# Decayed attention and experts: another order of scores, subtractions and expert passes

### What does this kernel compute?

```python
# L1_attn: 16 heads of 8 features, on each block of 128 rows
scores = einsum('bhqd,bhkd->bhqk', q, k) * SCALE
decay  = exp(-0.1 * abs(pos[:, None] - pos[None, :]))
esc    = einsum('bhqd,bhkd->bhqk', eq, ek) * SCALE * decay
attn   = softmax(scores + 0.5 * esc, axis=-1)
sup    = einsum('bhsd,hod->bhso', v, mix_w) + mix_b
mixed  = v + 0.3 * a * cos(p) * sup + 0.3 * a * sin(p) * roll(sup, 1, axis=-1)
ctx    = einsum('bhqk,bhkd->bhqd', attn, mixed)
out    = layernorm(hs + ctx @ Wo.T + bo)
# L1_ffn: the expert of the largest affinity, scaled by alpha
for e in range(8):
    h   = relu(xln @ w1[e] + b1[e])
    ffn = ffn + onehot[:, e:e+1] * (h @ w2[e] + b2[e])
out = x + alpha * ffn
```

### What does the change do?

In iteration k TensorE now issues the decayed scores of pair k+1 and right behind them the scores of pair k, ahead of both turns: consecutive pairs lie on opposite 64 rows. VectorE sums pair k, then decays pair k+1, then takes the maxima of pair k; what it does for the second group and for the finished blocks comes after the maxima. GpSimd subtracts first in pair 0, 1 and 6 and mixes afterwards. The first group's mix products (`g_sup`) move into the end of the cross-attention, the decayed projections come before the plain ones, and the second group's are all in iteration 3. The experts become one loop of 16 passes: the hidden pass of the second half's first expert stands ahead of the first half's last output pass, and its input is made two passes ahead.

```diff
         def l1a_pe(pe):
...
-            g_sup_pe(pe, 0)
+            g_turn_out_pe(pe, 1)
             for k in range(PAIRS + 1):
+                if k + 1 < PAIRS:
+                    e_scores_pe(pe, k + 1)
+                if 0 < k < PAIRS:
+                    s_scores_pe(pe, k)
                 if k > 0:
                     turn_p_pe(pe, 2 * k - 2)
-                if k + 1 < PAIRS:
-                    e_scores_pe(pe, k + 1)
                 if k == 0:
-                    g_turn_out_pe(pe, 1)
+                    g_out_pe(pe, 1)
...
                 if k > 0:
                     turn_p_pe(pe, 2 * k - 1)
-                if k + 1 < PAIRS:
-                    s_scores_pe(pe, k + 1)
-                if k == 0:
-                    g_out_pe(pe, 1)
...
-                if k == 2:
-                    for i_ in range(4):
-                        g_project_pe(pe, 1, i_)
                 if k == 3:
                     g_values_turned_pe(pe, 1)
+                    g_project_pe(pe, 1, "eq")
+                    g_project_pe(pe, 1, "ek")
+                    g_amp_pe(pe, 1)
+                    g_project_pe(pe, 1, "q")
+                    g_project_pe(pe, 1, "k")
                     g_values_pe(pe, 1)
-                    g_amp_pe(pe, 1)
...
         def l1a_act(act):
...
-                if k == 5:
+                if k == 6:
                     g_sin_act(act, 1)
...
         def l1a_dve(v):
+            decays_dve(v, 0)
+            g_sup_dve(v, 0)
             g_angles_dve(v, 0)
             for k in range(PAIRS):
-                decays_dve(v, k)
-                if k == 5:
-                    g_angles_dve(v, 1)
-                if k == 0:
-                    g_sup_dve(v, 0)
-                if k == 1:
-                    g_new_dve(v, 1)
-                if k == 3:
-                    g_queries_dve(v, 1)
-                    g_keys_dve(v, 1)
...
                 sums_dve(v, k)
                 if k == 0:
                     g_coefs_dve(v, 0)
-                if k == 5:
-                    g_coefs_dve(v, 1)
+                if k + 1 < PAIRS:
+                    decays_dve(v, k + 1)
                 maxima_dve(v, k)
-                if k == 1:
+                if k == 0:
+                    g_new_dve(v, 1)
+                if k == 2:
                     g_norm_dve(v, 1)
                 if k == 3:
                     t_norm_dve(v, 0)
+                    g_equeries_dve(v, 1)
+                    g_logits_dve(v, 1)
+                    g_queries_dve(v, 1)
+                    g_keys_dve(v, 1)
+                    g_values_dve(v, 1)
...
         def l1a_pool(g):
...
-            g_biases_pool(g, 0)
             for k in range(PAIRS):
-                if k == 0:
-                    g_mix_pool(g, 0)
-                if k == 1:
-                    g_root_pool(g, 1)
...
                 subtracts_pool(g, k)
-                if k == 2:
-                    g_biases_pool(g, 1)
-                if k == 5:
+                if k == 0:
+                    g_mix_pool(g, 0)
+                if k == 1:
+                    g_biases_pool(g, 0)
+                    g_root_pool(g, 1)
+                if k == 6:
                     g_mix_pool(g, 1)
...
         def l1f_pe(pe):
-            for f in range(2):
-                for e in range(NE):
-                    hidden_pe(pe, f, e)
-                    if e > 0:
-                        output_pe(pe, f, e - 1)
...
-                output_pe(pe, f, NE - 1)
+            for i_ in range(2 * NE):
+                f, e = i_ // NE, i_ % NE
+                hidden_pe(pe, f, e)
+                if i_ > 0:
+                    output_pe(pe, (i_ - 1) // NE, (i_ - 1) % NE)
...
+            output_pe(pe, 1, NE - 1)
...
         def l1f_dve(v):
...
+                if i_ == NE:
                     d_gate_turned_dve(v, 1)
                     d_bias_dve(v, 1)
...
+                if i_ + 2 < 2 * NE:
+                    expert_in_dve(v, (i_ + 2) // NE, (i_ + 2) % NE)
```

More of the change, by code:

```diff
@@ L76, in build @@
             "f_pool": [("f_ln_rstd", 1), ("f_before", 2), ("q_ln_rstd", 1), ("x1_bo", 1)],
-            "g_pe": [("g_ot", 1), ("g_y", 1), ("g_xt", 1), ("g_proj", 4), ("g_vt", 1), ("g_vn", 1), ("g_amp", 1),
-                     ("g_sup", 2)],
+            "g_pe": [("g_ot", 1), ("g_y", 1), ("g_xt", 1), ("g_vt", 1), ("eq", 1), ("ek", 1), ("g_amp", 1), ("q", 1),
+                     ("k", 1), ("g_vn", 1), ("g_sup", 2)],
             "g_act": [("g_oT", 1), ("g_xT", 1), ("g_v2T", 1), ("g_th", 2), ("g_abs", 1), ("g_sinp", 1), ("g_cosp", 1)],
[L80 to L84, removed]
+            "g_dve": [("g_x3", 1), ("g_ve", 1), ("g_eq", 1), ("g_z", 1), ("g_q", 1), ("g_kx", 4), ("g_vb", 1), ("g_s1", 1),
+                      ("g_s2", 1), ("g_amp3", 1), ("g_arg", 1), ("g_csin", 1), ("g_ccos", 1)],
+            "g_pool": [("g_rstd", 1), ("g_t2", 1), ("g_t1", 1), ("g_t3", 1), ("g_mixed", 1), ("g_shift", 1),
+                       ("g_xbo", 1)],
             "t_pe": [("t_ot", 1), ("t_o2t", 1), ("t_proj", 1)],
@@ L1102, in build @@
         o_T = tE[:, 0:512]
-        TAIL_STEPS = [("g_ot", 116), ("g_y", 117), ("g_xt", 121), ("q", 122), ("eq", 123), ("k", 124), ("ek", 125),
-                      ("g_vt", 126), ("g_vn", 126), ("g_amp", 127)]
+        TAIL_STEPS = [("g_ot", 116), ("g_y", 117), ("g_xt", 121), ("g_vt", 122), ("eq", 122), ("ek", 123), ("g_amp", 123),
+                      ("q", 124), ("k", 125), ("g_vn", 126), ("g_sup0", 127), ("g_sup1", 127)]
         TAIL_AT = dict(TAIL_STEPS)
@@ L1162, in ring_free_pe @@
                     pe.wait_ge(sem(RELEASE[kind_]), 2 * j_ + 2 if kind_ == "max" else j_ + 1)
-        TAIL_READ = {"g_ot": ("g_oT", 1), "g_y": ("g_x3", 1), "g_xt": ("g_xT", 1), "q": ("g_q", 1), "eq": ("g_eq", 1),
+        TAIL_READ = {"g_sup0": ("g_s1", 1), "g_sup1": ("g_s2", 1), "g_ot": ("g_oT", 1), "g_y": ("g_x3", 1), "g_xt": ("g_xT", 1), "q": ("g_q", 1), "eq": ("g_eq", 1),
                      "k": ("g_kx", 4), "g_vt": ("g_v2T", 1), "g_vn": ("g_vb", 1), "g_amp": ("g_z", 1)}
@@ L1353, in tail_pe @@
                 g_turn_pe(pe, 0)
-            for i_, kind in enumerate(PROJ):
-                if N == TAIL_AT[kind]:
-                    g_project_pe(pe, 0, i_)
             if N == TAIL_AT["g_vt"]:
                 g_values_turned_pe(pe, 0)
+            if N == TAIL_AT["eq"]:
+                g_project_pe(pe, 0, "eq")
+            if N == TAIL_AT["ek"]:
+                g_project_pe(pe, 0, "ek")
+            if N == TAIL_AT["g_amp"]:
+                g_amp_pe(pe, 0)
+            if N == TAIL_AT["q"]:
+                g_project_pe(pe, 0, "q")
+            if N == TAIL_AT["k"]:
+                g_project_pe(pe, 0, "k")
             if N == TAIL_AT["g_vn"]:
                 g_values_pe(pe, 0)
-            if N == TAIL_AT["g_amp"]:
-                g_amp_pe(pe, 0)
+            if N == TAIL_AT["g_sup0"]:
+                g_sup_pe(pe, 0)
         def x1_pe(pe):
@@ L1557, in x1_dve @@
                 if N == TAIL_AT["eq"]:
-                    g_queries_dve(v, 0)
-                if N == TAIL_AT["k"]:
-                    g_keys_dve(v, 0)
+                    g_equeries_dve(v, 0)
                 if N == TAIL_AT["ek"]:
@@ L1563, in x1_dve @@
                 if N == TAIL_AT["g_amp"]:
+                    g_logits_dve(v, 0)
+                if N == TAIL_AT["k"]:
+                    g_queries_dve(v, 0)
+                    g_keys_dve(v, 0)
+                if N == TAIL_AT["g_vn"]:
                     g_values_dve(v, 0)
@@ L1622, in build @@
         neg_max2 = amp_w[:, 672:704]
-        PROJ = ("q", "eq", "k", "ek")
-        PROJ_MAT = ("L1a_qT", "L1a_eqT", "L1a_kT", "L1a_ekT")
+        PROJ = ("eq", "ek", "q", "k")
+        PROJ_MAT = {"q": "L1a_qT", "eq": "L1a_eqT", "k": "L1a_kT", "ek": "L1a_ekT"}
         SQ_HD = 1.0 / math.sqrt(HD)
@@ L1629, in build @@
         MISC = (5, 7)
-        MISC_ORDER = [("g_sup0", 0), ("g_sup1", 0), ("g_ot", 1), ("g_y", 1), ("g_xt", 1), ("g_proj", 1), ("t_ot", 0),
-                      ("g_v", 1), ("t_o2t", 0), ("t_proj", 0), ("g_sup", 1), ("t_ot", 1), ("t_o2t", 1), ("t_proj", 1),
+        MISC_ORDER = [("g_ot", 1), ("g_y", 1), ("g_xt", 1), ("t_ot", 0), ("g_v", 1), ("g_proj", 1), ("t_o2t", 0),
+                      ("t_proj", 0), ("g_sup", 1), ("t_ot", 1), ("t_o2t", 1), ("t_proj", 1),
                       ("t_ot", 2), ("t_xt", 0), ("t_o2t", 2), ("t_xt", 1), ("d_aff", 0), ("t_proj", 2),
@@ L1634, in build @@
                       ("d_aff", 1), ("d_gate_t", 1), ("d_b2", 1)]
-        MISC_READ = {"g_sup0": ("g_s1", 1), "g_sup1": ("g_s2", 1), "g_ot": ("g_oT", 1), "g_y": ("g_x3", 1),
+        MISC_READ = {"g_ot": ("g_oT", 1), "g_y": ("g_x3", 1),
                      "g_xt": ("g_xT", 1), "t_ot": ("t_norm", 1), "t_o2t": ("t_o2T", 1), "t_proj": ("t_res", 1),
@@ L1658, in misc_free_pe @@
                 pe.wait_ge(*at("g_v2T", j_))
+                pe.wait_ge(*at("g_vb", j_))
                 pe.wait_ge(*at("g_z", j_))
@@ L1711, in g_turn_pe, with g_project_pe @@
```

(149 more changed lines are left out.)

### What does the profiler show before the change?

One profiled execution on the slowest core, in us unless ns is written; L12 is line 12 of the kernel. 1 busy time (PEld: TensorE's weight loads), 2 busy tenths in 40 slices (PEclk: granted clock), 3 DMA queues, 4 the chain that ended last, 5 costly groups with the idle time before them and its releaser, 6 DMA issues.

```text
span 496.1 us, 11615 instructions
## 1 busy us (share of the span) xinstructions
PE 411.1 (83%) x4682; PEld 266.0 (54%) x4682; DVE 320.2 (65%) x761; ACT 254.9 (51%) x423; POOL 112.7 (23%) x193
## 2 busy tenths in 40 slices
PE   2998888676688898989999898996869896997797
PEld 1676656362245455555555555553334434796697
DVE  4547374758787889999999998657533445543322
ACT  1356254431156667777877778863331524352352
POOL 3134655271601010000001000113511234110000
PEclk9999889995569989999999999999555555799999
DMA  7997647528822235554445443232000000000000
GB/s 254 343 315 199 231 101 234 175 63 288 180 54 56 64 71 107 126 116 102 110 122 119 102 103 91 87 88 85 1 0 1 1 0 1 1 3 0 12 1 11
DMA packets 31093, 49.83 MB, mean 100 GB/s; under 512 B 6480, under 2 KB 20120, under 8 KB 29144
## 3 DMA queue, kind: packets, MB, share of 16 engines
q1 hardware_dynamic: 30480, 48.84, 35.3%
q10 hardware_dynamic: 432, 0.20, 0.3%
q0 software_dynamic: 128, 0.06, 0.1%
HBM read 36.97 MB, written 12.12 MB: 99 GB/s over the span
## 4 chain that ended last, share of the span: by engine, by line
PE 53%; DVE 28%; ACT 9%; issue 5%; DMA 2%; POOL 2%; SPq 0%; DVEq 0%; ACTq 0%; POOLq 0%
DVE tC L1481 18%; PE ps L2345 6%; PE ps L2362 6%; PE ps L1315 5%; PE ps L1269 4%; PE ps L1792 3%; ACT arena L1460 3%; PE ps L1771 3%; PE ps L1782 3%; PE ps L403 3%; PE ps L363 2%; PE ps L1298 2%; PE ps L375 2%; PE ps L379 2%; DMA arena<-in_ctx_t 2%
## 5 line engine op out<-in xcount | busy, mean ns | idle before, releaser
L1481 DVE TENSOR_REDUCE tC<-ps 128x1 f32<-128x512 f32 x256 | 161.0, 682 | 24.1 <-PE ps L1269 23.7
L1460 ACT ACTIVATE arena<-ps 128x1024 f32<-128x1024 f32 x128 | 129.6, 1023 | 36.8 <-PE ps L1298 33.6
L1315 PE MATMUL ps<-arena 128*9 128x128 f32 x2048 | 81.4, 277 | 6.5 <-ACT arena L1460 5.9
L1269 PE MATMUL ps<-arena 64*128 64x512 bf16 x256 | 67.4, 413 | 2.5 <-DVE tC L1481 2.4
L1298 PE MATMUL ps<-arena 64*128 64x128 bf16 x1024 | 57.2, 220 | 0.3 <-DVE arena L822 0.3
L1315 PEld LDWEIGHTS ps<-arena 128*9 128x9 f32 x2048 | 43.5, 90 | 22.8 <-ACT arena L1460 11.5
L1298 PEld LDWEIGHTS ps<-arena 64*128 64x128 bf16 x1024 | 40.8, 95 | 13.7 <-ACT arena L1460 2.3
L2393 ACT ACTIVATE arena<-ps,EC 128x256 f32<-128x256 f32 x64 | 26.2, 470 | 27.8 <-PE ps L2345 27.8
L1269 PEld LDWEIGHTS ps<-arena 64*128 64x128 bf16 x256 | 18.1, 94 | 38.1 <-issue 21.3
L1588 POOL TENSOR_TENSOR tC<-tC 128x4 bf16<-128x4 f32 x16 | 3.4, 209 | 139.4 <-DVE tC L1485 139.4
L2460 DVE SCALAR_TENSOR_TENSOR xN<-ps,small,xN 128x128 f32<-128x128 f32 x32 | 9.8, 347 | 39.0 <-PE ps L2362 39.0
(11 more groups left out here) (275 smaller groups left out, 592.3 us busy)
## 6 DMA issues: line engine op xcount, KB each, us to landing
k_parts_d<-arena SPq DMA_DIRECT2D x4, 1536.0 KB, 7.6
arena<-k_parts_d SPq DMA_DIRECT2D x32, 192.0 KB
v_units<-arena SPq DMA_DIRECT2D x4, 1152.0 KB, 10.0
arena<-v_units SPq DMA_DIRECT2D x16, 288.0 KB, 7.0
arena<-in_ctx_t SPq DMA_DIRECT2D x8, 512.0 KB, 6.6
arena<-in_ctx SPq DMA_DIRECT2D x8, 512.0 KB, 8.7
arena<-k_parts_d SPq DMA_DIRECT2D x32, 128.0 KB
arena<-in_w SPq DMA_DIRECT2D x16, 256.0 KB, 3.7
```

The lines of the kernel that those rows point to most:

```text
L1269: pe.matmul(bank(ring_bank("chunk", c)), q_of(n, 0)[rows, g_, :], k_slot[u][rows, g_, k_ * BANK:(k_ + 1) * BANK], start=True, stop=True).t ...
L1315: m = pe.matmul(ps[32 * h_:32 * h_ + PV_COLS, 6 * BANK:6 * BANK + 128], v_slot[u][:, kt * HQ * PV_COLS + h_ * PV_COLS:kt * HQ * PV_COLS + ...
L1460: act.activation(p_ring[k2 % 4], ps[:, 2 * BANK * (k2 % 2):2 * BANK * (k2 % 2) + 2 * BANK], ACT.Exp).then_inc(sem("exp1"), 1)
L1481: v.tensor_reduce(chunk_max[n % 2][:, at:at + 1], bank(ring_bank("chunk", c)), AX.X, ALU.max, negate=True).then_inc(sem("max_taken"), 1)
```

### What were the times without the change?

| | |
|---|---|
| time, median of 3 runs | 491.61 us (489.88 to 492.65) |
| profiled execution: time, span | 497.92 us, 496.1 us |
| TensorE matmul busy over the span | 411.1 us (83%) |
| VectorE, ScalarE, GpSimd busy | 320.2, 254.9, 112.7 us |
| first decayed scores start (chain) | 336.09 us |
| first turn of a pair starts (chain) | 347.93 us |
| first expert pass starts (chain) | 424.19 us |
| last instruction of VectorE starts (chain) | 493.15 us |

### Faster or slower?

Run time went down by 2.9%.

The changed kernel takes 478.73 us (median of 4 runs, 477.74 to 482.96) against 492.13 us of the kernel before (median of 4 runs, 489.88 to 495.64): a ratio of 0.971, 95% interval 0.966 to 0.976, or 14.4 us of 492.13. The forecast was 477 us, between 467 and 486.

A forecast was written before the change was run, and what follows sets the result against it. The prediction took TensorE, at a low granted clock of 0.50, to set the pace between the cross-attention and the experts. Its terms, -8 + 5 - 8 - 4 = -15 us, gave 477 us, between 467 and 486.

The forecast's parts named there:

- The scores of both kinds share TensorE's time: Cross-attention to experts: plain and decayed scores, issued back to back on opposite 64 rows, overlap; saves 8 of at best 12.5 us.
- The copies out of the one turn bank come into the open: Attention turns: the second turn waits for ScalarE's first copy, no longer covered by scores; about half exposed, costing 5 us.
- VectorE's and GpSimd's moves: Attention turns: second group's projections and mixing moved behind the sums take 8 us off 11.9 us idle for exponentials.
- The shorter pipeline stays covered: Attention pairs: sum, decay, half the maxima, subtract and exponential, about 5 us, fit under a pair's 6 to 7 on TensorE.
- The granted clock stays at 0.50: Between cross-attention and experts: TensorE stays at the 1.2 GHz level, since the change makes its work thinner, not denser.
- Joined expert passes: Turn of the experts' halves, 457.40 to 466.54 us: the work needs some 5.3 us, so 4 us go.
- The forecast of the slower end: Attention: no score overlap, copies fully exposed, exponentials 2 us later per pair; ends near 495 us; slower given 0.04.

### Why the prediction held, and where its terms did not

The main cause of the gain is that the scores of one pair and the decayed scores of the next now run side by side on opposite halves of TensorE's rows. With the same order but the second kind waiting for the first, the kernel took 487.66 us, a ratio of 0.988 to the kernel before where the changed one has 0.971: 8.4 of the 14.4 us, known to some 4 us, and 7.4 us between the two traces. The joined expert passes are the next 4.0 us: with them undone the kernel took 483.55 us, ratio 0.979, and the traces have 3.7 us in the experts' stretch. What is left, about 2 us, cannot be divided: with the joined experts and the moves of the second group's work, of the mixing and of the subtractions, but the old order of scores, the kernel took 489.65 us, ratio 0.990, and with the new order and the scores in sequence 0.988, a difference well inside the intervals of both.

The prediction's sum was -8 + 5 - 8 - 4 = -15 us, and the time lies 1.7 us above its 477. Point by point:

- *The scores of both kinds share TensorE's time: 8 of 12.5 us.* The size held at 8.4. Its reason, that today's overlap of the row groups is incomplete, did not: both kinds take 2.08 us together, as one kind did alone. At one clock, 0.50, an iteration with the scores side by side took 10.26 us and one with the scores in sequence 12.35, so the whole 2.1 us was gained there. Over the stretch, waits take part of it back: TensorE is done sooner and meets exponentials that aren't ready. With the scores in sequence the turns waited 3.8 us for exponentials, side by side 8.9 us.
- *The copies out of the one turn bank come into the open: 5 us back.* The turns' waits for copies rose from 4.6 to 8.6 us, so this mechanism is there, at 4.0 us. As a cost of the new order it does not show: with the scores in sequence and the copies exposed (6.9 us of waits) the kernel was no slower than with the old order, 0.988 against 0.990. Together with VectorE's new order, the new order of scores cut the waits for exponentials from 10.8 to 3.8 us.
- *VectorE's and GpSimd's moves take away 8 of the 11.9 us that the turns wait for exponentials.* This term was the largest error. With these moves but the old order of scores, the waits were 10.8 us and the gain about 1 us. It took the new order on both TensorE and VectorE to get the waits down to 3.8 us. In the changed kernel they are 8.9 us, 3.0 less than before. One step that was passed over: the second group's work was moved behind the maxima of pair 3, but that is still ahead of the sums of pair 4, and ScalarE's decayed keys, which need it, stand ahead of the exponentials of pair 3 and make the turn wait 3.3 us. With these keys one iteration later the stretch was 2.0 us shorter and that wait was gone.
- *The shorter pipeline stays covered, a chain of about 5 us under 6 to 7 us of a pair on TensorE.* It did not: the turns still waited 8.9 us for exponentials, and 5.6 us with the decayed keys moved out of the way. The 6 to 7 us had no row behind them; one iteration of the changed kernel took 4.16 us.
- *The granted clock stays at 0.50.* It did not: the stretch has a mean of 0.70 in three traces with the scores side by side (the changed kernel, the one with the experts in halves, the one with the keys later), and single iterations between 0.50 and 0.99. In the traces without, it is 0.56 and 0.60 (the kernel before, with a stretch of 88.1 and 84.6 us), 0.59 and 0.59 (the old order of scores) and 0.61 (the scores in sequence). So in these traces the higher clock came with the shared array. It is worth something of its own: an iteration that had 0.99 took 4.16 us where the same one with the scores in sequence had 0.50 and took 8.92, and 4.76 us is more than the 2.1 us that sharing alone saved at 0.50. How much of the 8.4 us is the array shared and how much the clock that came with it was not separated over the whole stretch.
- *Joined expert passes: 4 us.* Measured 4.0 by ratio and 3.7 in the traces, where the forecast had put it: 11.0 us became 7.2 between the first half's seventh output pass and the second half's second hidden pass.

So the total came out near the forecast in part by luck: the copies' cost of 5 us that did not show and most of the 8 us from the moves that did not come are two errors of similar size and opposite signs. The overlap and the joined experts, the other two terms, were right in size. The forecast of the slower end, near 495 us if the scores did not overlap, was too dark: without overlap the kernel was still faster than before, 0.988 (0.981 to 0.995).

### What carries over to other kernels?

Products that use a quarter or a half of the array's rows are paired first with each other, then looked at for what else can run on the rows left idle, here the next pair's product of another kind: the second one took no time of its own on TensorE. Such an order on one engine asks for its partner on the others: with VectorE's new order but TensorE's old one, VectorE stood 17.0 us waiting for decayed scores, and the kernel took 494.41 us, ratio 0.997, against 489.65 us, ratio 0.990, with the old order on both. And work that is moved away from one wait has to be followed to the next consumer on every engine's queue: behind one pair's maxima was ahead of the next pair's sums and exponentials.

### What was not expected of the hardware?

Four fp32 products of 32 rows each, on four different row groups, took 2.08 us at a granted clock of 0.50, the same as two. The Trainium skill, "TensorE: Matmul & The Clock Gate", Part 3 on packing small matmuls, says that matmuls placed on different 32x32 tiles of the array run concurrently. The trace agrees, with 350.27 and 350.28 us as the starts of the two kinds.

The granted clock of the stretch rose from 0.56 to 0.70 while TensorE's busy time fell from 69.4 of 88.1 us to 47.1 of 72.6, and a window with 9.05 of 10 us busy stood at 0.50 before. The Trainium skill, "TensorE: Matmul & The Clock Gate", Part 1, says that activity releases the throttle. Measured by matmul time, these rows of the attention go the other way, and the measurement decides here; the experts' stretch, 62.4 of 65.9 us busy at 0.97, agrees. The higher clock came with the scores side by side (0.61 with them in sequence); which property of the work lifted it stays open.
